# A fused loop of FFN, recurrence and FFN: three VectorE steps at other places in the pass, and ScalarE's gate functions next to each other

## The diff under test

In VectorE's order, the recurrence input moves from between the two gated products of block B to behind B's block scales. The recurrence result and block B's statistics move ahead of the spread of block A. On ScalarE, the sigmoid of the gate `r` now follows the two sigmoids of the decay and comes before the GELU; TensorE projects `r` before `v` to match. `r` and `v` change PSUM banks, and the waits follow the new order.

```diff
-        REC_BANKS = {"x": 4, "a": 2, "r": 5, "v": 0, "out": 1}
+        REC_BANKS = {"x": 4, "a": 2, "r": 0, "v": 5, "out": 1}
...
-        rrv = Steps(sem("r_gates_values"), ["v", "r"])
+        rrv = Steps(sem("r_gates_values"), ["r", "v"])
...
                 def gates_values(j):
-                    e.wait_ge(rrv.sem, rrv.at(j, "r"))
+                    e.wait_ge(rrv.sem, rrv.at(j, "v"))
...
             # VectorE
                     gated(B, i - 3, 0)
-                    recurrence_input(i - 2)
                     gated(B, i - 3, 1)
                     h_scales(B, i - 3)
+                    recurrence_input(i - 2)
                     h_spread(B, i - 3)
...
                     h_scales(A, i - 1)
+                    recurrence_result(i - 2)
+                    norm(B, i - 2)
                     h_spread(A, i - 1)
-                    recurrence_result(i - 2)
                     h_magics(A, i - 1)
-                    norm(B, i - 2)
                     h_rounded(A, i - 1)
...
             # ScalarE
                     decays(i - 2)
+                    gates(i - 2)
                     values(i - 2)
-                    gates(i - 2)
                     residual(i - 2)
...
             # TensorE
-                    free(rrv, i - 2, "r")
+                    free(rrv, i - 2, "v")
...
                     free(A.silu[0], i, "silu")
+                    projected(i - 1, "r")
+                    free(A.hTs, i - 1, "h01")
                     projected(i - 1, "v")
-                    free(A.hTs, i - 1, "h01")
-                    projected(i - 1, "r")
                     free(ra, i - 1, "oma")
                     up(A, i, 0)
-                    free(rrv, i - 1, "v")
+                    free(rrv, i - 1, "r")
                     gate(A, i, 1)
```

## The program it belongs to

```python
# x: (1, 4096, 256)
x = x + time_mix(layernorm(x))                 # stage 1, not touched
x = x + ffn(layernorm(x))                      # block A of the fused loop
x = x + recurrence(layernorm(x))               # the recurrence
x = x + ffn(layernorm(x))                      # block B, same weights as A

def ffn(x):                                    # I = 704
    gate, y = fp4_linear(x, w_gate), fp4_linear(x, w_up)
    return fp4_linear(silu(gate) * y, w_down)  # fp4: blocks of 16, scale = max|x| / 6, rounded to a grid

def recurrence(x):
    n = rmsnorm(x) * w_norm
    a, r, v = split(n @ W_in)                  # 3 x 256 columns
    a, r, v = sigmoid(a), sigmoid(r), gelu(v)
    u = (1 - a) * (r * v) * sigmoid(lambda_log)
    h_t = a_t * h_(t-1) + u_t                  # along the sequence
    return x + h @ W_out
```

## The kernel as it stood

| | before |
|---|---|
| time, median of 3 | 2367.72 us (2366.03 to 2374.45) |
| profiled execution, its own time | 2367.38 us |
| span of the profile | 2365.6 us |
| TensorE matmul busy | 1696.1 us (72%) |
| VectorE busy | 1700.5 us (72%) |
| ScalarE busy | 841.5 us (36%) |
| fused loop, 1900 to 2300 us: TensorE / VectorE / ScalarE busy | 360.88 / 335.38 / 150.17 us of 400 |
| fused loop, 1900 to 2300 us: granted TensorE clock | 0.95 |

### Profiler output for the unedited kernel

The page is one execution under the profiler, slowest core; times in us unless marked ns, Lnnn a source line. Parts: engine busy times, 40 slices in busy tenths (PEclk is TensorE's granted clock), DMA queues, the critical chain, the costliest instruction groups (busy, mean ns, idle before and its releaser), DMA issues. The chain is left out here.

```text
span 2365.6 us, 61605 instructions
## 1 busy us (share of the span) xinstructions
PE 1696.1 (72%) x25378; PEld 1249.2 (53%) x25378; DVE 1700.5 (72%) x3313; ACT 841.5 (36%) x1476; POOL 280.1 (12%) x420
## 2 busy tenths in 40 slices
PE   3676776676686577676676652378998999988985
PEld 2454554554455455455455442256666666666663
DVE  3777767867757767767677744658888888888874
ACT  3334424423433433433442411133343333433341
POOL 1110110110111011011010000012112111111110
PEclk8776776776776676677677655689999999999997
DMA  1000000000000000000000003000000000000000
GB/s 60 10 7 11 7 16 11 7 16 11 7 16 11 7 16 11 7 16 16 11 3 11 11 12 131 2 0 5 5 4 4 9 4 4 4 4 4 9 5 9
DMA packets 22676, 30.61 MB, mean 13 GB/s; under 512 B 1184, under 2 KB 21792, under 8 KB 22048
## 3 DMA queue, kind: packets, MB, share of 16 engines
q1 hardware_dynamic: 22432, 27.02, 3.5%
HBM read 18.63 MB, written 8.39 MB: 11 GB/s over the span
## 5 line engine op out<-in xcount | busy, mean ns | idle before, releaser
L512 DVE TENSOR_TENSOR tm_Xp<-tm_Xp,tm_tmp 128x30 f32<-128x30 f32 (+14 forms) x480 | 207.2, 432 | 16.5
L508 DVE TENSOR_TENSOR tm_tmp<-tm_Mp,tm_Xp 128x30 f32<-128x30 f32 (+14 forms) x480 | 170.5, 355 | 11.1 <-DVE tm_Xp L512 1.1
L1826 PE MATMUL backps<-WG,a_xqT 128*128 128x352 f32 x512 | 162.6, 472 | 5.2 <-ACT a_xqT L1720 4.4
L1826 PE MATMUL backps<-WG,b_xqT 128*128 128x352 f32 x512 | 157.2, 465 | 0.7 <-ACT b_xqT L1720 0.7
L916 PE MATMUL mixps<-tm_mix_weights,tm_yT 128*128 128x256 f32 x128 | 60.0, 649 | 125.7 <-DVE tm_yT L533 125.7
L916 PE MATMUL mixps<-tm_AQm,tm_BK 64*32 64x256 f32 x2048 | 107.9, 501 | 53.9 <-ACT tm_AQm L716 52.0
L296 POOL TENSOR_TENSOR tm_xm<-tm_xm,tm_xT 128x512 f32<-128x512 f32 x64 | 73.6, 1152 | 583.8 <-DVE tm_xm L376 583.8
L916 PE MATMUL mixps<-tm_xm,tm_mix_weights 128*128 128x256 f32 (+1 forms) x576 | 135.6, 390 | 0.3 <-POOL tm_xm L296 0.3
L1826 PEld LDWEIGHTS backps<-WG,a_xqT 128*128 128x128 f32 x512 | 98.1, 194 | 59.5 <-ACT a_xqT L1720 6.9
L1826 PEld LDWEIGHTS backps<-WG,b_xqT 128*128 128x128 f32 x512 | 96.7, 191 | 57.3 <-issue 6.1
L533 DVE TENSOR_TENSOR tm_SS<-mixps,tm_Hs 128x64 f32<-128x64 f32 x128 | 28.2, 220 | 132.9 <-PE mixps L919 132.2
(11 more groups left out here) (275 smaller groups left out, 3967.8 us busy)
## 6 DMA issues: line engine op xcount, KB each, us to landing
tm_xres<-x SPq DMA_DIRECT2D x16, 256.0 KB, 2.7
tm_xin<-x SPq DMA_DIRECT2D x16, 256.0 KB, 2.7
after_time_mix<-tm_xres SPq DMA_DIRECT2D x16, 256.0 KB, 2.1
X<-after_time_mix SPq DMA_DIRECT2D x4, 1024.0 KB, 13.1
out<-X SPq DMA_DIRECT2D x16, 256.0 KB, 2.1
tm_mix_weights<-mix SPq DMA_DIRECT2D x1, 2380.0 KB, 8.4
w_gu_raw<-wgu SPq DMA_DIRECT2D x1, 1408.0 KB, 6.5
rec_weights<-rec SPq DMA_DIRECT2D x1, 1026.0 KB, 9.6
```

The costliest lines, as they stand in the source:

```text
L508: svec.done(e.tensor_tensor(prod, view(Mp, (t + 1) * CH + t, [[CH, rows], [0, cols]]), view(Xp, t * CH, [[0, rows], [1, cols]]), ALU.mult) ...
L512: svec.done(e.tensor_tensor(later, later, prod, ALU.add), f"X{t}")
L1826: ins = e.matmul(PS[:, chunk, 0:FH], F.xqT[:, t, h, :], WG[:, h, chunk, :], start=h == 0, stop=h == HF - 1)
```

## On the chip

The kernel now needs 3.2% more time.

The kernel after takes 2444.24 us (median of 4, 2439.57 to 2446.7) against 2366.88 us before (median of 4): 1.0322 times, 95% interval 1.0289 to 1.0355, or 77 us more. The range was 2394 to 2425 us.

The account below looks back on a forecast made before the run. TensorE and VectorE were taken to share the fused loop's path, TensorE the later. A 4.0 us delay less 1.0 us given back, 3.0 us over 14 passes, adds 42 us: 2410 us, range 2394 to 2425.

Parts of the forecast that it names:

- What bounds the loop: Fused loop, B's last up product to A's last gated product: TensorE and VectorE run side by side, TensorE later by 0.3 us.
- The rival by which VectorE alone sets the pass: Fused loop: if VectorE alone set the pass, dropping its 2.19 us wait in 14 passes gives 2337 us; faster had 0.07.
- The late input stops TensorE: TensorE's input transposes, ahead of A's gate product, wait for the later recurrence input; A's following products start 4.0 us later.
- The sum ended at the wait: A's gate, projections and up products start 4.0 us later, and A's second gated product on VectorE comes 4.0 us later.
- a gift of 1.0 us a pass: B's statistics and recurrence result move ahead of the spread, so B's normalisation ends earlier; 1.0 us a pass given back.
- The first half of the gift: TensorE's wait for B's quantised input: 0.52 us a pass saved, as B's normalisation is done before A's transposes.
- The second half: ScalarE, ahead of A's evictions: about 0.5 us of 1.09 us saved, as B's normalisation is done earlier.
- The table load saved on ScalarE: Adjoining the sigmoids saves a table load on ScalarE, which is off the path; no time was counted for it.
- The count of passes: Fused loop: the net 3.0 us a pass was taken over 14 passes, 42 us.

## Looking back

### Why the prediction had the direction and not the size

The main cause: VectorE writes the recurrence input behind B's second gated product and the maxima and reciprocals of block B, and TensorE, which works in order, has its transposes ahead of A's first gate product. In each pass TensorE stands still for 3.80 us until the input is there, and the gate product behind the wait runs at half clock for most of its time. With this one line moved in the kernel before, and nothing else, the kernel took 2443.96 us (1.0325 times); the whole change took 2444.24 us (1.0322). With this line put back and the rest kept, it took 2374.37 us (1.0026).

- **What bounds the loop: right.** The prediction held that VectorE and TensorE share the path, and that, from B's last up product to A's last gated product, TensorE is the later one by 0.3 us. The wait that the change removed from VectorE, 2.2 us ahead of the input, gave nothing: VectorE then waits longer for B's second up product (3.85 us in a pass after, 0.92 before). The rival by which VectorE alone sets the pass, 2337 us, fell with that, for the kernel became slower.
- **The late input stops TensorE: right, and nearly of the right size.** Predicted were 4.0 us a pass. The input's transposes start 4.0 us later in the pass and not 4.3 as forecast, and the gate product 3.6 us later; TensorE's wait is 3.80 us, and 57.5 us in its 15 occurrences. Moving the input's transposes behind the gate product on TensorE, with VectorE left as changed, brought the kernel down to 2393.05 us.
- **The sum ended at the wait: this is the step that failed.** The prediction moved all later TensorE work by the length of the wait, and kept its durations. But the granted clock fell from 1.00 to 0.56 in A's gate product behind the wait, which is half clock (1.2 of 2.4 GHz) for most of it; the product's stretch went from 2.5 to 4.1 us. In the mean of 13 passes these are 1.5 us a pass. With 3.2 us of matmuls whose result nothing reads put into the wait, the product, beginning at the same point of the pass, took 2.5 us again, and the kernel 2425.56 us, 19 us less, although TensorE had more to do. The Trainium skill, in "TensorE: Matmul & The Clock Gate", section "Why this matters for your kernels", warns of idle gaps between bursts of matmuls, after which the clock is back at half rate; the trace agrees, with 0.56 granted behind 3.8 us of idle time. Of the 28 such waits ahead of the gate product in the kernel after and in the one with the recurrence input alone moved, 27 had the slow product behind them and one had not. The price stood in the trace of the kernel before: in the first pass with a recurrence input TensorE waits 4.61 us for that input, and the same gate product behind it takes 4.70 us, with a granted clock of 0.52. Also, 1932.9 to 1939.4 us, right behind the 3.66 us wait for A's rounded activations, has a granted clock of 0.74.
- **The other moves were held to be a gift of 1.0 us a pass: a second step that failed.** The first half of the gift was TensorE's 0.52 us wait for B's quantised input. It did go, but it stood in only 7 of the 14 steady passes, 3.9 us in all; in the others TensorE, at a low clock, was not there earlier than the input. With the rest of the low-clock stretch around it, that part of the pass became 0.65 us shorter in the mean. The second half, 0.5 us from earlier evictions for A's down product, did not show with the recurrence input put back and the other moves kept: the down product starts 2.6 us after A's transposes begin in all passes but one, as in the kernel before, for the transposes themselves take 2.8 us there. In the kernel after, the same distance is 2.0 to 2.6 us, and how much of that is the evictions and how much the clock is open. Against the gift stands a cost that had no term: VectorE's stretch from A's second gated product to the end of its rounding became 0.6 us longer (TensorE waits 4.26 us in place of 3.66). That the other moves cause it is shown, as the kernel with them and without the late input has 4.26 us, and the kernel with the late input alone has 3.66. VectorE's busy times are the same; the starts have moved apart. One part is a step that now stands next to the one that needs it: from the start of the recurrence result to the start of the next instruction it is 0.81 us (2018.82 to 2019.63) and was 0.60 (1924.55 to 1925.15). The largest part, from the start of the aggregate of B's statistics to the start of the next instruction, is not of that kind: 0.46 us (2020.54 to 2021.00) against 0.16 (1927.78 to 1927.94), and the step behind it, the spread of A, does not need the statistics. Why it starts later is open, and no run split the result from the statistics. With the input put back, these other moves cost 6 us in all, with an interval of 2 to 10.
- **The table load saved on ScalarE: right.** ScalarE is 18 us less busy, and the kernel that keeps this with the recurrence input put back is no faster than the kernel before.
- **The count of passes.** The sum had 14. The new wait stands 15 times, the last time in the run-out of the loop, where no gate product of A is left behind it: 13 full passes carry 64 us and the run-out 7 us.

In numbers, for a pass: forecast 4.0 - 1.0 = 3.0 us. Found, in the mean of the 13 passes, each against the twelve usual passes before: 3.6 for the late input, 1.5 for the clock, 0.6 for VectorE's longer stretch, 0.1 in the projections, and 0.65 given back, which is 5.1 us. Of the 2.1 us a pass that were missing, the clock is 1.5, VectorE's longer stretch 0.6, the smaller gift 0.35 and the projections 0.1, and the late input is 0.4 the other way. The forecast 42 us stand against 71 us in the fused loop and 77 us in the medians (interval 68 to 84), which also hold the scatter of the stages ahead of the loop.

### What to carry to other kernels

In a loop where engines meet only through semaphores, moving one short step on a waiting engine is judged by who consumes it and what stands behind that consumer in its order: here a 0.7 us step that was placed behind 3.4 us of other work stopped TensorE for 3.8 us, and swapping two items in TensorE's order gave 51 of 77 us back. When a sum opens a new TensorE wait of several microseconds, price the work behind it from rows that stand behind a wait of like length in the same trace, not from rows at full clock: here 4.70 us behind a 4.61 us wait, against 2.63 us. And a "free" wait ahead of a step may sit where the engine would wait anyway; see what it waits for next before counting it as gain.

### What the runs showed of the hardware that was not expected

- After 3.80 us without work TensorE's clock was at half rate through most of the next product: eight records took 4.22 us in place of 2.63. It was so in all 14 passes of the kernel after that have this product, and in 13 of 14 with the recurrence input alone moved; in the other one the granted clock was 1.00 and the product took 2.53 us. After waits of 0.78 us (2.53 us for the same product), and of 0.69, 0.48 and 0.86 us one after the other (2.63 us, and 5.42 us for the projections), it was not.
- How long the clock stays low behind a wait of one length is not fixed. From A's transposes behind the wait for its rounded activations (4.26 us) to the transposes of B's input it took, in the mean of 13 passes, 6.0 us in the kernel after, 6.6 with seven added matmuls in the other wait, 5.7 with fourteen, 5.6 with the input's transposes behind the gate product, and 6.3 (5.6 to 7.2) with the input put back. In the kernel with seven this took back part of the gain. What sets it was not tested.
- One float32 matmul of 256 columns is two records here: 14 of them were 28 records and 6.21 us, at 0.22 us a record.
